# Adding the expert biases on the vector engine instead of the tensor engine, in a two-layer attention and mixture-of-experts kernel

## The chip, the cores and the metric

The program runs on one core of one Trainium2 chip. The metric is the device time of one execution in microseconds (us), as the median of several runs. A profiled execution has its own time, and inside it a span, from the first to the last instruction that the profile shows. The engines are named as in the profile: PE (matrix products), PEld (its weight loads), DVE (vector), ACT (scalar), POOL (GpSimd) and SP (which starts transfers).

## The reference

Two layers run one after the other on 2 x 1024 rows of 256 numbers. Each is a gated cross attention (16 heads over 77 context rows) and a gated mixture of 8 experts. A router picks 2 experts for a row in layer 0 and 4 in layer 1. Only the experts matter here. Cut to that:

```
# layer 0, for each expert e:
h = relu(x @ W1[e] + b1[e])            # 256 -> 1024
y = h @ W2[e] + b2[e]                  # 1024 -> 256
out = out + y * w[:, :, None]
# layer 1, for each expert e:
gate_up = x @ gate_up_proj[e].T + gate_up_proj_bias[e]    # 256 -> 2 x 512
gate = min(gate, 7);  up = clip(up, -7, 7)
h = (up + 1) * (gate * sigmoid(1.702 * gate))             # 512 wide
y = h @ down_proj[e].T + down_proj_bias[e]                # 512 -> 256
```

The matrix products of the experts are made from operands that are each split into a high and a low part, three products for each pair (high x high, high x low, low x high), so that the sum has nearly full single precision.

## The kernel before

The kernel is written by hand, engine by engine, with semaphores. Nothing reorders it: each engine goes through its instructions in the order of the code, and `need(engine, semaphore, count)` makes it stop until another instruction has counted the semaphore up. An instruction that stops holds up all that stands behind it on its engine.

The span has these stages: attention of layer 0 (38 to 215 us), the routing table and the first weights (to 260), the experts of layer 0 (to 573), keys and values of layer 1, attention of layer 1 (605 to 786), its table, the experts of layer 1 (823 to 1234), and the final weighted sums.

In the expert stages the routed rows lie in memory sorted by expert, in tiles of 128 rows: 39 tiles in layer 0 and 71 in layer 1. All engines step over the tiles in a software pipeline (`expert_steps`: three single steps, a loop of eight steps a round, and the remainder). In the step of tile t, PE does this, in this order (`experts` of PE, lines 1397 to 1488):

- in layer 1 only, the first two transposes of the hidden rows of tile t-1;
- `second_product` of tile t-2 into PSUM bank 5 (24 products of 256 columns in layer 0, 12 in layer 1, and one more, below);
- if t is the first tile of an expert, it waits until POOL has split that expert's weights (`split_done`);
- the other transposes of the hidden rows of tile t-1 into bank 3 (and 4 in layer 0);
- `first_product` of tile t, two halves of 512 columns, into banks 1 and 2, six products each and one more;
- `row_part` of tile t+1, two transposes into bank 0.

The "one more" is the bias. Row by row it has to be added to every output, so a product of a matrix of ones (`ones_r`) with `w_bias` is added to the same PSUM sum. `w_bias` holds the high part of the bias in its first partition, the low part in its second, and zeros in the other 126:

```
pe.matmul(ps[:, 1 + half, :], ones_r[:, :],
          at_slot(w_bias, slot, half * SC, SC), start=False, stop=True
          ).then_inc(hid_ready, 1)
```

ACT copies y of tile t-2 out of bank 5 (line 777), copies the transposed hidden rows of tile t-1 out as their high part `hT_hi` (783), in layer 0 applies Relu to the second half of the first product (789), in layer 1 computes the sigmoid-weighted gate from `gate_s` into bank 6 (799), and copies the transposed input rows of tile t+1 as `xT_hi` (770, `row_part`).

DVE makes the low part `hT_lo` of the hidden rows of tile t-1 (1179). In layer 0 it applies Relu to the first half (1187). In layer 1 it makes for each half `gate_s` (1195), `up_s` (1197) and their product `hid` (1206), which waits for ACT's 799; the low part of the input rows `xT_lo` (1162) stands between them in the second half. At the end `keep_places` copies the row numbers for the scatter (1170), and a register load from `tab` opens the next step (`place_of`, 1156).

POOL waits for y (`y_done`), scatters it to memory (644), and where tile t-1 is the first of its expert it goes on to `split` the next expert's weights into the other of two slots: it starts the load of the biases (509), makes `w_hi` (512), then `w_lo` (516), and starts the load of the raw weights after that. Before attention, POOL splits all biases into high and low parts (582, 585) and SP stores them (451).

## Time and profile before

| what | us |
|---|---|
| median of 3 runs | 1285.67 (1283.5 to 1287.46) |
| the profiled execution's own time | 1287.42 |
| its span | 1285.8 |
| PE busy | 1037.5 (81%) |
| DVE busy | 700.9 (55%) |
| POOL busy | 530.7 (41%) |
| ACT busy | 402.0 (31%) |

Busy time counts an instruction from its start to its end. On PE and DVE an instruction that waits for nothing starts before the one ahead of it has ended, so in the timelines what an instruction costs is the distance from its start to the next start, and not its own duration. In the chain of work that ended last, PE has 69% of the span and DVE 11%.

### The profile page before, as it was taken

The numbers are of one execution on the slowest core, as the hardware profiler recorded it, in microseconds if no ns is written. First come the engines' busy times: TensorE is split into PE (matmuls) and PEld (weight loads), VectorE is DVE, ScalarE is ACT, GpSimd is POOL, SyncE is SP. The second block draws the span as 40 slices with busy tenths as digits, with TensorE's granted clock in tenths as the row PEclk, the third lists the DMA queues.
The fourth block names the chain that finished last, engine by engine and source line by source line (L and its number), as shares of the span: only waits on it lengthen the run. The fifth ranks groups of instructions, "written<-read, shape, count | busy, mean of one in ns | idle before, by whom it ended". The sixth has DMA issues, their size and how long they took to land.

```text
span 1285.8 us, 28958 instructions
## 1 busy us (share of the span) xinstructions
PE 1037.5 (81%) x6610; PEld 925.0 (72%) x6611; DVE 700.9 (55%) x2015; ACT 402.0 (31%) x910; POOL 530.7 (41%) x631
## 2 busy tenths in 40 slices
PE   1799997088969989981889995399999999699930
PEld 1688886078969979981788885288888888588820
DVE  3367775723323323337587885466666666366636
ACT  1244443022313323320354552133333333233310
POOL 5124444735555165423235666153415422552100
PEclk8699997589989999995897997699999999899975
DMA  7001111332303222214122322231311231231147
GB/s 227 9 22 58 52 42 55 133 109 76 124 30 123 79 95 99 99 25 110 50 68 85 100 80 91 87 109 52 115 52 47 107 116 59 95 108 59 38 150 255
DMA packets 62539, 112.17 MB, mean 87 GB/s; under 512 B 19239, under 2 KB 48423, under 8 KB 60244
## 3 DMA queue, kind: packets, MB, share of 16 engines
q0 software_dynamic: 13424, 64.85, 14.0%
q1 hardware_dynamic: 40932, 38.73, 10.7%
q10 hardware_dynamic: 8064, 7.38, 1.7%
q14 instruction: 90, 0.74, 0.2%
q8 instruction: 29, 0.48, 0.2%
HBM read 72.68 MB, written 38.24 MB: 86 GB/s over the span
## 4 chain that ended last, share of the span: by engine, by line
PE 69%; DVE 11%; issue 5%; POOL 5%; DMA 4%; ACT 3%; SPq 1%; POOLq 1%; DVEq 1%; ACTq 0%
PE ps L1293 45%; PE ps L1360 5%; PE ps L1451 5%; PE ps L1424 4%; PE ps L1285 4%; POOL w_lo L516 3%; DMA x<-attended 2%; PE ps L1317 1%; PE ps L1384 1%; POOL w_hi L512 1%; PE ps L1329 1%; DVE xT_lo L1039 1%; PE ps L1440 1%; DVE key_lo L866 1%; DVE xt L904 1%
## 5 line engine op out<-in xcount | busy, mean ns | idle before, releaser
L644 POOL DMA_INDIRECT results<-ysb,y_at x110 | 107.2, 974 | 401.6 <-ACT ysb L777 207.3
L1179 DVE TENSOR_TENSOR hT_lo<-ps,hT_hi 128x512 fp32r<-128x512 f32 x149 | 99.5, 689 | 240.3 <-ACT hT_hi L783 240.3
L1293 PE MATMUL ps<-w_hi,xT_hi 128*128 x440 | 186.6, 424 | 2.9 <-DVE xT_lo L1162 2.9
L1293 PE MATMUL ps<-w_hi,hT_hi 128*128 x596 | 177.6, 298 | 3.5 <-DVE hT_lo L1179 3.5
L1293 PE MATMUL ps<-w_lo,xT_hi 128*128 x440 | 176.5, 401 | 0.0
L1293 PE MATMUL ps<-w_hi,xT_lo 128*128 x440 | 176.3, 401 | 0.0
L1293 PE MATMUL ps<-w_lo,hT_hi 128*128 x596 | 168.3, 282 | 0.0
L1293 PE MATMUL ps<-w_hi,hT_lo 128*128 x596 | 168.0, 282 | 0.0
L516 POOL TENSOR_TENSOR w_lo<-raw,w_hi 128x4096 fp32r<-128x4096 f32 x16 | 143.5, 8972 | 5.0 <-POOL w_hi L512 4.2
L1451 PE MATMUL ps<-ident,probs 128*128 128x128 f32 x596 | 96.9, 277 | 29.8 <-POOL w_lo L516 28.6
L1293 PEld LDWEIGHTS ps<-w_hi,hT_hi 128*128 128x128 f32 x596 | 113.4, 190 | 5.4 <-issue 4.3
L613 POOL DMA_INDIRECT dispatched<-rows,slot_at x96 | 95.9, 999 | 50.7 <-issue 22.7
L1293 PEld LDWEIGHTS ps<-w_lo,hT_hi 128*128 128x128 f32 x596 | 113.8, 191 | 0.0
L1293 PEld LDWEIGHTS ps<-w_hi,hT_lo 128*128 128x128 f32 x596 | 113.5, 190 | 0.0
L1293 PEld LDWEIGHTS ps<-w_hi,xT_lo 128*128 128x128 f32 x440 | 84.4, 192 | 20.5
L1293 PEld LDWEIGHTS ps<-w_hi,xT_hi 128*128 128x128 f32 x440 | 84.6, 192 | 19.9 <-issue 3.9
L777 ACT ACTIVATE ysb<-ps 128x256 f32<-128x256 f32 x110 | 42.4, 385 | 180.0 <-PE ps L1440 180.0
L1293 PEld LDWEIGHTS ps<-w_lo,xT_hi 128*128 128x128 f32 x440 | 85.0, 193 | 15.4
L783 ACT ACTIVATE hT_hi<-ps 128x512 fp32r<-128x512 f32 x149 | 84.9, 595 | 32.2 <-PE ps L1451 32.0
L1451 PEld LDWEIGHTS ps<-ident,probs 128*128 128x128 f32 x596 | 70.7, 143 | 31.6 <-POOL w_lo L516 18.5
L594 POOL TENSOR_TENSOR rs<-mv,eps_col 128x1 f32<-128x1 f32 x64 | 12.2, 191 | 188.6 <-DVE mv L1079 179.8
L1162 DVE TENSOR_TENSOR xT_lo<-ps,xT_hi 128x256 fp32r<-128x256 f32 x110 | 46.1, 419 | 80.4 <-ACT xT_hi L770 80.4
(187 smaller groups left out, 2280.5 us busy)
## 6 DMA issues: line engine op xcount, KB each, us to landing
raw<-in_weights POOLq DMA_DIRECT2D x17, 2048.0 KB
xm<-dispatched SPq DMA_DIRECT2D x110, 132.0 KB
raw<-results SPq DMA_DIRECT2D x16, 512.0 KB, 4.7
attended<-x ACTq DMA_DIRECT2D x32, 128.0 KB, 1.7
ysb<-results SPq DMA_DIRECT2D x16, 256.0 KB, 2.8
xt<-in_x SPq DMA_DIRECT2D x16, 128.0 KB, 2.1
x2in<-attended SPq DMA_DIRECT2D x16, 128.0 KB, 2.1
x<-attended SPq DMA_DIRECT2D x16, 128.0 KB, 5.3
```

Source lines behind the costliest of these rows:

```text
L516: pool.tensor_tensor(w_lo[:, slot, :], raw[:, :], w_hi[:, slot, :].bitcast(F32), ALU.subtract).then_inc(split_done, 1)
L613: pool.indirect_dma_start(out=dispatched[l], out_offset=bass.IndirectOffsetOnAxis(ap=slot_at[:, Z.slot, k:k + 1], axis=0), in_=rows[:, Z.s ...
L644: pool.indirect_dma_start(out=results[l], out_offset=bass.IndirectOffsetOnAxis(ap=y_at[:, t.slot8:t.slot8 + 1], axis=0), in_=y[:, t.slot8, ...
L777: act.activation(y[:, y_t.slot8, :], ps[:, 5, 0:D], ACT.Copy).then_inc(y_done, 1)
L783: act.activation(hT_hi[:, h * SC:(h + 1) * SC], ps[:, 3 + h, :], ACT.Copy).then_inc(hT_hi_done, 1)
L1162: dve.tensor_tensor(xT_lo[:, :], ps[:, 0, 0:D], xT_hi[:, :].bitcast(F32), ALU.subtract).then_inc(mT_lo_done, 1)
L1179: dve.tensor_tensor(hT_lo[:, h * SC:(h + 1) * SC], ps[:, 3 + h, :], hT_hi[:, h * SC:(h + 1) * SC].bitcast(F32), ALU.subtract).then_inc(hT_ ...
L1285: mm = pe.transpose(ps[:, bank, c * P:(c + 1) * P], src[:, c * P:(c + 1) * P], ident[:, :])
L1293: mm = pe.matmul(out, lhs, rhs, start=start and n == 0 and m == 0, stop=stop and n == len(terms) - 1 and m == 2)
L1360: mm = pe.matmul(ps[:, 7, at:at + SPAN * DV], probsT[:, c * P:(c + 1) * P], v_blocks[:, bass.ds(batch, 1), c, :].rearrange("p a n -> p (a ...
L1424: pe.matmul(ps[:, 1 + half, :], ones_r[:, :], at_slot(w_bias, slot, half * SC, SC), start=False, stop=True).then_inc(hid_ready, 1)
L1451: mm = pe.transpose(ps[:, 3 + c // 4, c % 4 * P:(c % 4 + 1) * P], hid[:, c * P:(c + 1) * P], ident[:, :])
```

## The change

The products with `ones_r` are taken out of PE. `w_bias` now holds the bias itself, unsplit and repeated in all 128 partitions: `split` loads it by a transfer that broadcasts one row of the input. What split and stored the biases at the start goes, and so do the memset of `w_bias` and `ones_r`.

DVE adds the biases when it reads the products. In layer 0 it writes both halves of `hid` as product plus bias, without Relu. Relu is applied when ACT copies the transposed rows out (`hT_hi`), and again in the instruction that makes `hT_lo`, which now takes the maximum with zero before it subtracts. In layer 1 DVE first writes product plus bias into PSUM bank 7 (`h_sum`), waits for that with the semaphore `sum_done`, and makes `gate_s` and `up_s` from it. The copy of y moves from ACT to DVE, behind `hT_lo`, with the bias added. To find the slot of the biases DVE loads the expert of each tile from `tab`. PE waits in layer 1 for `sum_done` instead of `up_done` before it writes bank 1 or 2 again.

The core of the diff, DVE first, then PE and POOL:

```
@@ DVE, experts, step @@
+                    for tile in (t, y_t):
+                        if tile and tile.c not in experts_of:
+                            experts_of[tile.c] = dve.value_load(
+                                tab[0:1, EXPERT, bass.ds(tile.at, 1)], min_val=0, max_val=E - 1)
...
-                            dve.tensor_tensor(
-                                hT_lo[:, h * SC:(h + 1) * SC], ps[:, 3 + h, :],
-                                hT_hi[:, h * SC:(h + 1) * SC].bitcast(F32), ALU.subtract
-                            ).then_inc(hT_lo_done, 1)
+                            if l == 0:
+                                dve.scalar_tensor_tensor(
+                                    out=hT_lo[:, cols], in0=ps[:, 3 + h, :], scalar=0.0,
+                                    in1=hT_hi[:, cols].bitcast(F32), op0=ALU.max,
+                                    op1=ALU.subtract).then_inc(hT_lo_done, 1)
...
+                    if y_t:
+                        need(dve, y_scattered[y_t.slot8], y_count(l, y_t))
+                        need(dve, y_ready, y_t.at + (MBASE[l] + 1))
+                        dve.tensor_tensor(y[:, y_t.slot8, :], ps[:, 5, 0:D],
+                                          bias(y_t, WIDE, D), ALU.add).then_inc(y_done, 1)
                     if t and l == 0:
...
-                        need(dve, hid_ready, t.at * 2 + 1)
-                        dve.tensor_scalar(hid[:, 0:SC], ps[:, 1, :], 0.0, None, ALU.max
-                                          ).then_inc(hid_dve, 1)
+                        for h, done in enumerate((hid_dve, hid_act)):
+                            need(dve, hid_ready, t.at * 2 + (h + 1))
+                            dve.tensor_tensor(hid[:, h * SC:(h + 1) * SC], ps[:, 1 + h, :],
+                                              bias(t, h * SC, SC), ALU.add).then_inc(done, 1)
                     if t and l == 1:
...
-                            dve.tensor_scalar(gate_s[:, half], ps[:, 1 + h, 0:GH], 7.0, None,
+                            need(dve, up_done, T)
+                            dve.tensor_tensor(h_sum, ps[:, 1 + h, :], bias(t, h * SC, SC),
+                                              ALU.add).then_inc(sum_done, 1)
+                            need(dve, sum_done, T + 1)
+                            dve.tensor_scalar(gate_s[:, half], h_sum[:, 0:GH], 7.0, None,
@@ PE, first_product and second_product @@
-                            need(pe, up_done, T * 2 + (half - 1))
+                            need(pe, sum_done, T * 2 + (half - 1))
...
-                        pe.matmul(ps[:, 1 + half, :], ones_r[:, :],
-                                  at_slot(w_bias, slot, half * SC, SC), start=False, stop=True
-                                  ).then_inc(hid_ready, 1)
...
-                    pe.matmul(ps[:, 5, 0:D], ones_r[:, :], at_slot(w_bias, slot, WIDE, D),
-                              start=False, stop=True).then_inc(y_ready, 1)
@@ POOL, split @@
-                pool.dma_start(w_bias[0:2, slot, :].bitcast(F32), split_bias[:, bass.ds(e, 1), :]
-                               .rearrange("h a n -> h (a n)")).then_inc(bias_loaded, 16)
+                pool.dma_start(w_bias[:, slot, :], a["biases"][bass.ds(e, 1), :].partition_broadcast(P)
+                               .rearrange("p a n -> p (a n)")).then_inc(bias_loaded, 16)
```

Two places show what the change does to the order. The first is DVE in one step of layer 1, in the single steps ahead of the loop. TENSOR_LOAD fills a register from `tab`, ISA and REGISTER_ALU are register and semaphore work of the sequencer, `probs` is the memory under `hid`, `gate_s` and `up_s`, and `ysb` is the memory under y. Before:

```order
L1156 TENSOR_LOAD tab
L1156 ISA x2
L1179 TENSOR_TENSOR hT_lo<-ps,hT_hi 128x512
L1195 TENSOR_SCALAR probs<-ps 128x256
L1197 TENSOR_SCALAR probs<-ps 128x256
L1206 SCALAR_TENSOR_TENSOR probs<-probs,ps 128x256
```

Now, at the same place:

```order
L1128 TENSOR_LOAD tab
L1128 ISA x2
L1159 TENSOR_LOAD tab
L1159 ISA x2
L1171 TENSOR_TENSOR hT_lo<-ps,hT_hi 128x512
L1177 ISA
L1177 TENSOR_TENSOR ysb<-ps,w_bias 128x256
L1193 REGISTER_ALU
L1193 ISA
L1193 TENSOR_TENSOR ps<-ps,w_bias 128x512
L1196 TENSOR_SCALAR probs<-ps 128x256
L1198 TENSOR_SCALAR probs<-ps 128x256
```

A second register load stands ahead of `hT_lo`, and the y copy and the 512-wide sum stand between `hT_lo` and the first `gate_s`. The second half of the step gets a sum of its own.

The second place is ACT in one step of layer 0's loop. Before:

```order
L777 ACTIVATE ysb<-ps 128x256
L257 REGISTER_ALU
L783 ACTIVATE hT_hi<-ps 128x512 x2
L257 REGISTER_ALU
L789 ACTIVATE probs<-ps 128x512
```

Now:

```order
L760 ACTIVATE hT_hi<-ps 128x512
L254 REGISTER_ALU
L760 ACTIVATE hT_hi<-ps 128x512
L254 REGISTER_ALU x2
L752 ACTIVATE xT_hi<-ps 128x256
```

The copy of y and the Relu of the second half are gone from ACT; both are now DVE's.

## Rows read from the trace of the kernel before

**Rows 1.** Busy time by stretch: start:end, length, PE, PEld, DVE, ACT, POOL, granted clock.

```profile
823.00:1234.00 411.00, 396.12 (x2341) 343.41 (x2341) 241.18 (x639) 137.68 (x355) 151.04 (x94) 0.98 0.24 77
```

**Rows 2.** Chain of work that ended last: start us, us, what.

```profile
61.72 0.14 issue
...
513.78 2.86 PE ps L1293 x24
...
543.10 2.86 PE ps L1293 x24
...
1011.20 1.44 PE ps L1293 x12
...
1055.15 1.43 PE ps L1293 x12
```

**Rows 3.** Timeline of PE and ACT, layer 1: start us, us, engine, line, what.

```profile
1012.47 0.28 PE L1440 MATMUL ps<-w_bias,ones_r 128*128 x1
...
1012.59 0.38 PE L1451 MATMUL ps<-ident,probs 128*128 128x128 f32 x2
...
1014.22 0.40 PE L1424 MATMUL ps<-w_bias,ones_r 128*128 x1
...
1014.45 0.39 PE L1293 MATMUL ps<-w_hi,xT_hi 128*128 x1
...
1016.08 0.38 PE L1285 MATMUL ps<-ident,xm 128*128 128x128 f32 x2
...
1016.50 0.39 ACT L770 ACTIVATE xT_hi<-ps 128x256 fp32r<-128x256 f32 x1 [1.00 <-PE ps L1285]
```

**Rows 4.** Timeline of DVE over one step of layer 1.

```profile
1066.77 0.41 DVE L1206 SCALAR_TENSOR_TENSOR probs<-probs,ps 128x256 f32<-128x256 f32 x1
1067.30 0.15 DVE L1170 CAST y_at<-xm 128x1 uint32 x1
1068.72 0.69 DVE L1179 TENSOR_TENSOR hT_lo<-ps,hT_hi 128x512 fp32r<-128x512 f32 x1 [1.27 <-ACT hT_hi L783]
1069.68 0.42 DVE L1195 TENSOR_SCALAR probs<-ps 128x256 f32<-128x256 f32 x1 [0.26 <-PE ps L1424]
1070.02 0.41 DVE L1197 TENSOR_SCALAR probs<-ps 128x256 f32<-128x256 f32 x1
1070.63 0.42 DVE L1206 SCALAR_TENSOR_TENSOR probs<-probs,ps 128x256 f32<-128x256 f32 x1 [0.20 <-ACT ps L799]
1071.31 0.42 DVE L1195 TENSOR_SCALAR probs<-ps 128x256 f32<-128x256 f32 x1 [0.25 <-PE ps L1424]
...
1072.31 0.41 DVE L1206 SCALAR_TENSOR_TENSOR probs<-probs,ps 128x256 f32<-128x256 f32 x1
1072.66 0.15 DVE L1170 CAST y_at<-xm 128x1 uint32 x1
```

**Rows 5.** Timeline of ACT and DVE in one step of layer 0.

```profile
502.20 0.39 ACT L777 ACTIVATE ysb<-ps 128x256 f32<-128x256 f32 x1 [2.40 <-PE ps L1440]
502.58 1.09 ACT L783 ACTIVATE hT_hi<-ps 128x512 fp32r<-128x512 f32 x2
...
503.21 1.29 DVE L1179 TENSOR_TENSOR hT_lo<-ps,hT_hi 128x512 fp32r<-128x512 f32 x2 [2.89 <-ACT hT_hi L783]
```

**Rows 6.** Timeline of DVE, an instruction and one that waits for it.

```profile
17.14 0.30 DVE L856 TENSOR_SCALAR kT<-ps,bk 128x77 f32<-128x77 f32 x1
17.47 0.20 DVE L859 CAST kT_hi<-kT 128x77 fp32r<-128x77 f32 x1
```

**Rows 7.** Timeline of DVE, a register load ahead of an instruction.

```profile
823.66 0.15 DVE L1170 CAST y_at<-xm 128x1 uint32 x1 [0.56 <-issue]
```

**Rows 8.** Who waited for whom: us in total, times, longest.

```profile
PE ps L1451 <- POOL w_lo L516: 28.6, 4, 10.6
```

**Rows 9.** Busy time of PE by stretch: start:end, length, busy (count), granted clock.

```profile
312.00:316.00 4.00, 1.08 (x9) 1.00 0.00 0
...
1106.00:1107.00 1.00, 0.00 (x0) 0.50 0.00 0
```

More of the change, by code:

```diff
@@ L177, in build_program @@
         hT_lo = sb("hT_lo", [P, WIDE], R32)
-        b_hi, b_lo = [t[:, 0:BPART] for t in (hT_hi, hT_lo)]
         xm = sb("xm", [P, 4, ROW])
@@ L447, in _ @@
                 sp.dma_start(idle_part(k), idle_rows).then_inc(zeros_stored, 16)
-            for part, t in enumerate((b_hi, b_lo)):
-                sp.wait_ge(bias_split, part + 1)
-                sp.dma_start(split_bias[part].rearrange("e n -> (e n)").rearrange(
-                    "(p n) -> p n", p=P), t.bitcast(F32)).then_inc(bias_stored, 16)
             with sp.Fori(0, NT // 4 - 1) as j:
@@ L528, in _ @@
             make(pool.memset(idle_rows, 0.0))
-            make(pool.memset(w_bias[:, :, :].bitcast(F32), 0.0))
             make(pool.memset(flat_v[:, :, :, :], 0.0))
@@ L573, in _ @@
             make(pool.memset(probs[:, :, FLAT:], 0.0))
-            make(pool.tensor_copy(ones_r[:, :], ones[:, :]))
             all_made()
@@ L783, in step @@
                             act.activation(hT_hi[:, h * SC:(h + 1) * SC], ps[:, 3 + h, :],
-                                           ACT.Copy).then_inc(hT_hi_done, 1)
-                    if t and l == 0:
-                        need(act, hT_ready, t.at * 2)
-                        need(act, hid_ready, t.at * 2 + 2)
-                        act.activation(hid[:, SC:WIDE], ps[:, 2, :], ACT.Relu
-                                       ).then_inc(hid_act, 1)
+                                           ACT.Relu if l == 0 else ACT.Copy
+                                           ).then_inc(hT_hi_done, 1)
                     if t and l == 1:
@@ L1171, in keep_places @@
                                     xm[:, t.slot, bass.ds(place + D, 1)]).then_inc(y_at_done, 1)
+                experts_of, stretch = {}, []
                 def step(j, s):
@@ L1175, in step @@
                     place = place_of(n) if n else None
+                    y_t = row_tile(l, j, s, 2)
+                    bias = lambda tile, c0, n: w_bias[
+                        :, bass.ds(experts_of[tile.c] & 1, 1), c0:c0 + n].rearrange(
+                            "p a n -> p (a n)")
+                    if not stretch or stretch[-1] is not j:
+                        stretch.append(j)
+                        experts_of.clear()
+                    for tile in (t, y_t):
+                        if tile and tile.c not in experts_of:
+                            experts_of[tile.c] = dve.value_load(
+                                tab[0:1, EXPERT, bass.ds(tile.at, 1)], min_val=0, max_val=E - 1)
@@ L1421, in first_product @@
                              at_slot(w_hi, slot, k * WIDE + half * SC, SC),
-                             at_slot(w_lo, slot, k * WIDE + half * SC, SC)) for k in range(KD)],
-                            stop=False)
-                        pe.matmul(ps[:, 1 + half, :], ones_r[:, :],
-                                  at_slot(w_bias, slot, half * SC, SC), start=False, stop=True
-                                  ).then_inc(hid_ready, 1)
+                             at_slot(w_lo, slot, k * WIDE + half * SC, SC)) for k in range(KD)]
+                            ).then_inc(hid_ready, 1)
                 halves = KH[l] // 4
@@ L1437, in second_product @@
                          at_slot(w_hi, slot, W2AT + k * D, D),
-                         at_slot(w_lo, slot, W2AT + k * D, D)) for k in range(KH[l])],
-                        stop=False)
-                    pe.matmul(ps[:, 5, 0:D], ones_r[:, :], at_slot(w_bias, slot, WIDE, D),
-                              start=False, stop=True).then_inc(y_ready, 1)
+                         at_slot(w_lo, slot, W2AT + k * D, D)) for k in range(KH[l])]
+                        ).then_inc(y_ready, 1)
                 def hidden_transposes(t, cols):
@@ L1540 @@
         "gates": np.concatenate([i["g_xattn"], i["g_ffn"]]),
-        "biases": biases.reshape(P, -1), "weights": w,
+        "biases": biases, "weights": w,
     }
```

40 lines of the change are left out of this document (15 added, 25 removed).

## The prediction
> **What bounds the kernel now.** I read the busy times of the stages first, then the chain of work that ended last, then the timeline of single steps. In layer 1's experts PE is busy for 396.1 of 411 us, and DVE for only 241 [rows 1]. The chain runs along PE's products, tile after tile, at a fixed distance: from 1011.20 to 1055.15 are eight steps of layer 1, 5.49 us each, and from 513.78 to 543.10 four steps of layer 0, 7.33 us each [rows 2]. So both expert stages are PE's. The exceptions are four waits of PE for the split weights, 28.6 us in all, the longest 10.6 [rows 8]. By the splits that stand in the chain, three of them are in layer 0 and one is in layer 1.
>
> A low busy share of DVE does not mean that it has room. In layer 1 PE, ACT and DVE pass each tile around, and what counts is the length of that round. In the step shown, DVE stands still before `hT_lo` (1.27 us, for ACT's `hT_hi`), and for about 0.25 us before each `gate_s`, for PE's products [rows 4]. The round is nearly closed as it is.
>
> **What PE loses.** A bias product of 512 columns takes 0.23 us from its start to the next start (1014.22 to 1014.45), one of 256 columns 0.12 (1012.47 to 1012.59) [rows 3]. Per tile that is 2 x 0.23 + 0.12 = 0.58 us, in 39 and in 71 tiles. PE's step becomes 6.75 us in layer 0 and 4.91 in layer 1.
>
> **Layer 0.** DVE's step there is `hT_lo` twice (1.29 us [rows 5]), y, two 512-wide adds, `xT_lo` and a small copy. At 0.69 us for 512 wide and 0.42 for 256 [rows 4], that is 1.29 + 0.42 + 1.38 + 0.42 + 0.15 = 3.66 us of 6.75, so PE stays the bound and its 0.58 us a step is gained. The maximum inside `hT_lo` costs nothing that I can find a row for; I take the duration of the plain form, and at twice that DVE would still be within the step.
> What is lost is at the splits. POOL starts a split only after it has scattered y of the tile before, and y now comes later. Before, ACT had y at 502.20 + 0.39 = 502.59. Now it stands behind both `hT_lo`, which start at 503.21 and take 0.60 us each from start to start (1.29 less 0.69), so it is done at 503.21 + 1.20 + 0.42 = 504.83, 2.24 us later [rows 5]. ACT no longer has y ahead of `hT_hi`, which could give back up to 0.38 us, but the transposes end just there, so I count nothing. Where PE waits for a split, those 2.24 us are added: 3 x 2.24 = 6.7. The steps that PE runs while POOL is splitting gain nothing either, as PE only waits longer. A split is longer than a step, since PE waited up to 10.6 us for one that had been under way [rows 8]. I estimate one such step for a long wait and two for each shorter one, five in all. So layer 0: 34 x 0.58 = 19.7 gained, less 6.7, gives **-13.0**, between -20 (y's delay hidden) and -8 (a bias transfer, now 655 KB instead of 10, that lands up to 1.5 us after `w_hi` at each of the three).
>
> **Layer 1.** Here the round grows. I start at the end of the second `hid` of a tile and follow the code. To the transposes on PE 0.14 (as for another pair of transposes that waits for DVE [rows 2]); from their start to ACT's copy 0.42 (1016.08 to 1016.50 [rows 3]); from `hT_hi` to `hT_lo` 0.63 (502.58 to 503.21 [rows 5]); from `hT_lo` to y 0.60; from y, 256 wide, to the first sum 0.34 (as 1069.68 to 1070.02 [rows 4]). `gate_s` now waits for the sum: its 0.69 plus 0.03, as 17.14 + 0.30 to 17.47 [rows 6], so 0.72. Then from `gate_s` to `hid` 0.95 (1069.68 to 1070.63), to the second sum 0.34, again 0.72, from `gate_s` to the second `hid` 1.00 (1071.31 to 1072.31), and its own 0.41 [rows 4]. The sum is 0.14 + 0.42 + 0.63 + 0.60 + 0.34 + 0.72 + 0.95 + 0.34 + 0.72 + 1.00 + 0.41 = 6.27 us. No row has DVE writing a 512-wide sum from PSUM to PSUM; the nearest is `hT_lo`, and I take its 0.69.
> The register loads are beside this. One load ahead of an instruction left DVE idle for 0.56 us [rows 7]. Two, behind the small copy, which starts 0.35 us after `hid` (1072.31 to 1072.66), end about 1.15 to 1.2 us after the round's start, just when `hT_hi` is there too (0.14 + 0.42 + 0.63 = 1.19). A third load in one step of eight adds 0.56 / 8 = 0.07. I take 0.10 for both: **6.37 us a step, 0.88 more than now**. PE, with 4.91 us of work, then waits twice a step, about 0.9 us for the first `hid` and 0.5 for the second, and its saving is worth nothing here.
> Of 71 steps I count 69, as two pass while PE waits for the one split; the later y and the longer steps change that wait by up to 2 us either way, and I take nothing. So layer 1: 69 x 0.88 = **+60.7**.
>
> **The rest.** At the start POOL loses a memset of `w_bias` and the split of the biases, and SP two stores, but the first products wait for a transfer and not for POOL, so nothing is gained; 0 to -1 us.
>
> **The sum.** -13.0 + 60.7 = +47.7 us. The profiled execution took 1287.42 (span 1285.8), which becomes 1335.1; from the median, 1285.67, the forecast is **1333 us**.
>
> **Rivals.**
> (a) The wait between sum and `gate_s` costs nothing. Then both distances of 0.72 are 0.60, as between instructions that don't wait: 69 x 0.24 = 17 us less, 1317. Rows 6 speak against it: the waiting instruction starts 0.03 us after the end of the other, while in rows 4 starts lie 0.34 apart at a duration of 0.42. The Trainium skill, page "VectorE: DVE Perf Modes", section "The DRAIN you can't avoid", says that an instruction of this engine waits for the one ahead to drain anyway, so that a semaphore between them adds nothing. The trace does not agree: 0.34 against 0.42 without a wait. Chance 0.07.
> (b) The sequencer's work shows. Each add has register work ahead of it. In rows 4 the small copy starts 0.35 us after `hid` in one step and 0.53 in the other, so such work can cost 0.18. At three adds a step that is 0.54 x 69 = 37 us, up to 1370. Against it: it can run while the instruction ahead executes. Chance 0.15.
> (c) PE's clock falls in layer 1, because PE now stops twice a step. At 0.50 instead of 1.00 its 4.91 us become 9.8, 3.4 more than the round; in a fifth of the steps that is about +50 us, 1380 and beyond. Against it: with 1.08 us of work in 4 us the granted clock was still 1.00, and 0.50 was seen after some five us of idle time [rows 9]. The Trainium skill, page "TensorE: Matmul & The Clock Gate", section "A second HAM failure mode: psum-queue depth-cycling", says that short idle times between groups of products, again and again, can make the clock swing between its levels; no stretch of layer 1 before has such gaps. Chance 0.05.
> (d) Part of the round is hidden, so that a step takes 5.7 to 6.1 us: 1287 to 1315. It would need `hT_lo` to start before the second `hid` is through PE and ACT, which the code forbids, or distances that are each a tenth shorter. Chance 0.08.
> (e) Faster than before: only DVE's own starts bound layer 1, with the 1.19 us through PE and ACT hidden. They are 0.35 + 0.60 + 0.34 + 0.72 + 0.95 + 0.34 + 0.72 + 1.00 = 5.02 us, under the present 5.49: 69 x -0.47 = -32, with layer 0 1285.7 - 13 - 32 = 1241. The point that decides is a step of 5.49 + 13.0 / 69 = 5.68 us; below it the change wins. Chance 0.05.
>
> **Chances and range.** The forecast, 1322 to 1350, has 0.60, (a) 0.07, (b) 0.15, (c) 0.05, (d) 0.08, (e) 0.05. A range from 1308 to 1365 takes in the forecast, (a), most of (b) and a little of (d), some 0.8 in all. Faster by over 0.3% (about what a measurement of this kernel can tell from no change) is (e), 0.05; within 0.3% is the lowest part of (d), 0.03; slower is the rest, 0.92.
>
> **What would show it.** In the new profile layer 1's chain should go from `hid` through two transposes, `hT_hi`, `hT_lo`, y, sum, `gate_s` and so on, at 6.3 to 6.5 us a step, with DVE before PE in that stretch of the chain; layer 0's steps should be 6.75 us apart, and its three waits for `w_lo` longer by two to four us each. A step of layer 1 near 4.9 us, or PE still without gaps there, would make the forecast wrong as (e); gaps on DVE that no engine explains would be (b); a granted clock under 0.9 in layer 1 would be (c).

## The result and the profile after

| what | before | after |
|---|---|---|
| median of 4 runs each, us | 1285.95 (1283.5 to 1287.46) | 1371.11 (1367.54 to 1373.93) |
| ratio | | 1.0663, 95% interval 1.0633 to 1.0693 |
| span of the profiled execution | 1285.8 | 1369.3 |

The change makes the kernel 6.6% slower. The forecast was 1333 us with a range from 1308 to 1365: the direction is right, and the time is 6 us above the range.

The chain's shares before, from its page:

```profile
PE 69%; DVE 11%; issue 5%; POOL 5%; DMA 4%; ACT 3%; SPq 1%; POOLq 1%; DVEq 1%; ACTq 0%
```

Busy time and the chain's shares, from the page of after:

```profile
PE 1033.7 (75%) x6280; PEld 886.4 (65%) x6281; DVE 840.2 (61%) x2306; ACT 350.5 (26%) x761; POOL 526.3 (38%) x627
...
PE 41%; DVE 24%; issue 12%; DVEq 6%; POOL 6%; DMA 5%; ACT 5%; SPq 1%; POOLq 1%; ACTq 0%
```

DVEq is DVE's sequencer, which loads registers and handles semaphores, and issue is time in which the engine of the chain waited for nothing that the profile shows. Issue and DVEq together went from 6% to 18%. In layer 1 these pieces lie between DVE's instructions, as the chain further down shows. Layer 1's experts, by stretch, with the columns of [rows 1]:

```profile
814.00:1319.00 505.00, 409.67 (x2128) 319.49 (x2128) 350.70 (x852) 119.81 (x284) 150.77 (x94) 0.97 0.21 70
```

The stretch took 411 us [rows 1] and takes 505, while the granted clock is nearly the same (0.98, now 0.97). From its first product to the last transfer out of it, it grew by 93.6 us. Layer 0 went the other way. The chain there, which answers to its part of [rows 2]:

```profile
508.12 2.88 PE ps L1294 x24
...
521.66 2.88 PE ps L1294 x24
```

Two steps take 13.54 us, so one takes 6.77, against 7.33. The keys of layer 1, which follow these experts, start at 564.95 instead of 574.26, 9.3 us earlier. Together: 93.6 - 9.3 = 84.3 us, where the span grew by 83.5; all the rest is worth -0.8.

**A step of layer 1.** DVE's timeline in after, which answers to [rows 4] (the sum is the 512-wide `TENSOR_TENSOR` from `ps` to `ps`, `gate_s` and `up_s` are the two `TENSOR_SCALAR` behind it, and `hid` is L1207):

```profile
1091.24 0.41 DVE L1207 SCALAR_TENSOR_TENSOR probs<-probs,ps 128x256 f32<-128x256 f32 x1
1091.73 0.15 DVE L1142 CAST y_at<-xm 128x1 uint32 x1
1093.38 0.69 DVE L1171 TENSOR_TENSOR hT_lo<-ps,hT_hi 128x512 fp32r<-128x512 f32 x1 [1.50 <-ACT hT_hi L760]
1093.99 0.42 DVE L1177 TENSOR_TENSOR ysb<-ps,w_bias 128x256 f32<-128x256 f32 x1
1094.32 0.69 DVE L1193 TENSOR_TENSOR ps<-ps,w_bias 128x512 f32<-128x512 f32 x1
1095.05 0.42 DVE L1196 TENSOR_SCALAR probs<-ps 128x256 f32<-128x256 f32 x1
1095.39 0.41 DVE L1198 TENSOR_SCALAR probs<-ps 128x256 f32<-128x256 f32 x1
1096.02 0.42 DVE L1207 SCALAR_TENSOR_TENSOR probs<-probs,ps 128x256 f32<-128x256 f32 x1 [0.22 <-ACT ps L771]
1096.36 0.69 DVE L1193 TENSOR_TENSOR ps<-ps,w_bias 128x512 f32<-128x512 f32 x1
...
1098.09 0.41 DVE L1207 SCALAR_TENSOR_TENSOR probs<-probs,ps 128x256 f32<-128x256 f32 x1
```

From one second `hid` (1091.24) to the next (1098.09) it is 6.85 us. Read the distances against the forecast: `hT_lo` to y 0.61 (0.60 forecast), y to sum 0.33 (0.34), sum to `gate_s` 0.73 (0.72), `gate_s` to `hid` 0.97 (0.95), on to the second sum 0.34 (0.34), second sum to second `hid` 1.73 (1.72). One distance is off: from `hid` to `hT_lo` it is 2.14, where the forecast has 0.41 + 0.14 + 0.42 + 0.63 + 0.10 = 1.70.

What stands there shows in the chain of after at a turn of the loop (L1128 is the load of the place, L1159 that of an expert):

```profile
1057.19 0.31 DVEq L1128
...
1057.91 0.30 DVEq L1159
...
1058.62 0.31 DVEq L1159
...
1059.33 0.08 DVE hT_lo L1171
```

The first load starts at 1057.19, the second at 1057.91 and the third at 1058.62: 0.72 us each. They run one after the other and hold `hT_lo` back. In this turn of eight tiles the distances from `hT_lo` to `hT_lo` are 6.56, 7.67, 7.35, 6.89, 6.57, 6.71, 6.85 and 6.57 us, 55.2 in all, 6.90 on average. The two long ones are those with three loads ahead of `hT_lo`, as the code has them: the first step of the loop, behind the branch, and the second, where the register of y's tile isn't there yet either. The third load makes them 1.10 and 0.78 us longer than the shortest step.

Who waited for whom, over both expert stages of after:

```profile
PE ps L1447 <- DVE probs L1207: 81.2, 101, 2.0
...
PE ps L1447 <- POOL w_lo L507: 34.6, 5, 13.4
...
DVE hT_lo L1171 <- issue: 26.0, 11, 2.5
```

PE now waits for `hid`, a row that the kernel before did not have among its long ones. The waits for the split weights went from 28.6 us in four [rows 8] to 34.6 in five: in layer 0 from 17.9 to 27.3, in layer 1 from 10.7 to 7.3.

### The profile page after: what moved, and what is told of

Its sections match the earlier page's. It is cut to its first block, busy times and chain, and to the rows that moved or that the text cites. A ratio compares the mean times of both kernels' runs of the same rounds, so it can differ in the third digit from the quotient of the medians.

```text
span 1369.3 us, 29204 instructions
## 1 busy us (share of the span) xinstructions
PE 1033.7 (75%) x6280; PEld 886.4 (65%) x6281; DVE 840.2 (61%) x2306; ACT 350.5 (26%) x761; POOL 526.3 (38%) x627
## 4 chain that ended last, share of the span: by engine, by line
PE 41%; DVE 24%; issue 12%; DVEq 6%; POOL 6%; DMA 5%; ACT 5%; SPq 1%; POOLq 1%; ACTq 0%
PE ps L1294 26%; DVE ps L1193 6%; PE ps L1361 5%; PE ps L1447 4%; POOL w_lo L507 3%; DVE probs L1196 3%; PE ps L1286 2%; DVEq L1159 2%; ACT ps L771 2%; DMA x<-attended 2%; DVE probs L1198 2%; DVEq L1128 2%; DVE probs L1207 1%; PE ps L1318 1%; PE ps L1330 1%
## 5 line engine op out<-in xcount | busy, mean ns | idle before, releaser
L1447 PE MATMUL ps<-ident,probs 128*128 128x128 f32 x596 | 106.6, 294 | 118.0 <-DVE probs L1207 81.2
L1294 PE MATMUL ps<-w_hi,xT_hi 128*128 x440 | 190.3, 432 | 2.9 <-DVE xT_lo L1134 2.6
L1294 PE MATMUL ps<-w_hi,hT_hi 128*128 x596 | 180.5, 303 | 3.8 <-DVE ysb L1177 3.8
L1447 PEld LDWEIGHTS ps<-ident,probs 128*128 128x128 f32 x596 | 66.7, 145 | 148.2 <-DVE probs L1207 100.7
L1166 DVE SCALAR_TENSOR_TENSOR hT_lo<-ps,hT_hi 128x512 fp32r<-128x512 f32 x78 | 50.6, 687 | 143.6 <-ACT hT_hi L760 143.6
L771 ACT ACTIVATE ps<-probs 128x256 f32<-128x256 f32 x142 | 55.1, 388 | 287.6 <-DVE probs L1196 287.6
L1171 DVE TENSOR_TENSOR hT_lo<-ps,hT_hi 128x512 fp32r<-128x512 f32 x71 | 49.1, 692 | 121.1 <-ACT hT_hi L760 95.1
L1193 DVE TENSOR_TENSOR ps<-ps,w_bias 128x512 f32<-128x512 f32 x142 | 98.3, 692 | 6.6 <-PE ps L1294 6.3
```

Source lines behind the costliest of these rows:

```text
L771: act.activation(ps[:, GLU_BANK, half], gate_s[:, half], ACT.Gelu_apprx_sigmoid).then_inc(glu_done, 1)
L1166: dve.scalar_tensor_tensor(out=hT_lo[:, cols], in0=ps[:, 3 + h, :], scalar=0.0, in1=hT_hi[:, cols].bitcast(F32), op0=ALU.max, op1=ALU.subt ...
L1171: dve.tensor_tensor(hT_lo[:, cols], ps[:, 3 + h, :], hT_hi[:, cols].bitcast(F32), ALU.subtract).then_inc(hT_lo_done, 1)
L1193: dve.tensor_tensor(h_sum, ps[:, 1 + h, :], bias(t, h * SC, SC), ALU.add).then_inc(sum_done, 1)
L1294: mm = pe.matmul(out, lhs, rhs, start=start and n == 0 and m == 0, stop=stop and n == len(terms) - 1 and m == 2)
L1447: mm = pe.transpose(ps[:, 3 + c // 4, c % 4 * P:(c % 4 + 1) * P], hid[:, c * P:(c + 1) * P], ident[:, :])
```

## The experiments

Theory **L**: the register loads ahead of `hT_lo` (two a step, three at two steps of a turn) are what the forecast undersized. Rivals: the loads are hidden, and what is missing is the register work ahead of the three adds (**R**); PE's clock after its gaps (**C**); and for layer 0 the transfers of the widened biases. Ratios are to runs of the kernel before on the same chip, whose medians lay between 1285.3 and 1287.1 us; in brackets is the 95% interval.

**a_fewer_loads: one load a step instead of two.** The value of `place_of`, the same number, serves as the next tile's expert.

```
                     place = place_of(n) if n else None
+                    if n:
+                        experts_of[n.c] = place
```

> DVE takes a tile's slot from the register that it loads a step earlier for the scatter, so a step has 1.4 register loads instead of 2.25. Theory L (the loads stand ahead of hT_lo and hold it up after hT_hi is there, about 0.44 us a step of layer 1): a step of layer 1 falls from 6.86 to about 6.4 us, the time from 1371 to about 1341. Theory R (the missing part is the register work ahead of the three adds, the loads are hidden): no change, 1371.

Measured: 1364.87 us, ratio 1.0617 (1.0576 to 1.0657). Some 6 us less than after, not 30. The interval overlaps that of after, so the time alone would not tell it from R's 1371; in the trace the stage, from the first `hT_lo` to the last, is 7.9 us shorter. DVE's timeline shows where the gain went:

```profile
1087.46 0.41 DVE L1209 SCALAR_TENSOR_TENSOR probs<-probs,ps 128x256 f32<-128x256 f32 x1
...
1089.04 0.69 DVE L1173 TENSOR_TENSOR hT_lo<-ps,hT_hi 128x512 fp32r<-128x512 f32 x1 [0.93 <-ACT hT_hi L760]
1089.64 0.41 DVE L1179 TENSOR_TENSOR ysb<-ps,w_bias 128x256 f32<-128x256 f32 x1
1090.21 0.70 DVE L1195 TENSOR_TENSOR ps<-ps,w_bias 128x512 f32<-128x512 f32 x1
```

`hid` to `hT_lo` is 1.58, the forecast's round without loads (1.60). But y to sum is now 0.57 instead of 0.33: the register work ahead of the sum, hidden before, now shows. A plain step takes 6.52. So L's mechanism holds ahead of `hT_lo` and R's work appears behind it; neither theory had both.

**b_y_first** moves y's add ahead of `hT_lo`, and **c_both** is a and b together.

```
+                    if y_t:
+                        ...
+                        dve.tensor_tensor(y[:, y_t.slot8, :], ps[:, 5, 0:D],
+                                          bias(y_t, WIDE, D), ALU.add).then_inc(y_done, 1)
                     if h_t:
                         for h in range(halves):
```

> On DVE y stands ahead of hT_lo, in both layers, all loads kept. Theory L: in layer 1 the loads and y are now both done before hT_lo and nothing is won there, as the loads already fill that time; in layer 0 POOL starts its splits about 2.2 us earlier, three or four waits shorter: about 1363. Theory R: in layer 1 DVE has spare time ahead of hT_lo, y leaves the round there and a step falls by 0.33 us as well, 69 x 0.33 = 23: about 1340.

> Fewer loads and y first together. Theory L: 0.44 for the loads and 0.33 for y, which now fits into the time freed, a step of layer 1 near 6.1 us, and the earlier splits of layer 0: about 1310. Theory R: as y first alone, about 1340.

Measured: b 1373.25, ratio 1.0682 (1.0602 to 1.0762); c 1359.56, ratio 1.0575 (1.0526 to 1.0625). No theory had these times: for b L said 1363 and R 1340, for c 1310 and 1340. R's gain from y did not come: in layer 1 of b `hT_lo` to `hT_lo` is 6.67 us in plain steps and 8.0 and 7.56 in the two long ones, 9 us more over the stage. In layer 0 of b the keys start at 557.07 against 564.95, since POOL gets y earlier, as L had it; so b's gain of 7.9 there was eaten by layer 1.

**f_third_load: one more load a step**, of a number that is not used.

```
+                    if t:
+                        dve.value_load(tab[0:1, EXPERT, bass.ds(t.at, 1)], min_val=0,
+                                       max_val=E - 1)
                     if h_t:
```

> One more register load at the start of each step on DVE, its value not used. Theory L: 0.56 us more in each of layer 1's 71 steps and nothing in layer 0, where DVE has room: about 1411. Theory R: the loads are hidden, 1371 to 1380.

Measured: 1432.51, ratio 1.1143 (1.1077 to 1.1208), 61 us more than after, and more than L said. That the loads are hidden, as R has it, is out. A plain step took 7.2 to 7.4, 0.6 more for a load. The turn took 10.8 to 11.0; its chain:

```profile
1082.87 0.06 DVEq L299
1082.93 2.74 issue
```

Behind the loop's branch (L299) the sequencer stood for 2.74 us; after has 0.24 at the same place. The chain doesn't say what it waited for. The DMA queue of kind "instruction" carried more, as the pages of after and of f say (packets, MB, share):

```profile
q14 instruction: 92, 0.75, 0.2%
```

```profile
q14 instruction: 128, 1.05, 0.3%
```

In f one of these packets, of 8 KB, starts 1.0 us behind the branch each of the seven times that the loop goes back (here at 1083.87), and the pause is there each time; where the loop ends, at 1342.32, there is neither. After has packets behind most of its branches too, 0.4 to 0.6 us behind at several, but none at 1.0, and no such pause. This points to the loading of instructions; no run separates it. Layer 0 was unchanged (keys at 563.56), as DVE has room there.

**g_no_slot: no register load for the biases, and no register work in the adds.** Every add reads a fixed slot of zeros, so the biases are missing from the result; the bias transfers go to the other slot.

```
                     bias = lambda tile, c0, n: w_bias[
-                        :, bass.ds(experts_of[tile.c] & 1, 1), c0:c0 + n].rearrange(
-                            "p a n -> p (a n)")
...
+                        :, 0:1, c0:c0 + n].rearrange("p a n -> p (a n)")
```

> The expert biases are left out: every add reads a fixed slot of zeros, so DVE needs no expert register, no extra loads and no register work for the adds; the same adds and sums run, and the broadcast transfers go to the other slot. Theory T (what was missing in the forecast is DVE's sequencer: two register loads of 0.66 us and the register work ahead of hT_lo and the first sum, three loads at each turn of the loop, and the fall of PE's clock behind that): a step of layer 1 is 6.3 us, the turn of the loop costs little, the granted clock stays at 1.00 there, 1371 - 69 x 0.6 = 1330. Theory S (the adds themselves are dearer than their rows): 1360 or more.

Measured: 1328.29, ratio 1.0319 (1.0290 to 1.0349). DVE's timeline:

```profile
1063.50 0.41 DVE L1200 SCALAR_TENSOR_TENSOR probs<-probs,ps 128x256 f32<-128x256 f32 x1
...
1065.07 0.69 DVE L1164 TENSOR_TENSOR hT_lo<-ps,hT_hi 128x512 fp32r<-128x512 f32 x1 [0.93 <-ACT hT_hi L761]
1065.68 0.41 DVE L1170 TENSOR_TENSOR ysb<-ps,w_bias 128x256 f32<-128x256 f32 x1
1066.05 0.70 DVE L1186 TENSOR_TENSOR ps<-ps,w_bias 128x512 f32<-128x512 f32 x1
```

Every step is 6.33 us, those at the turn too, against 6.27 for the round in the forecast without its allowance for loads. From the first `hT_lo` to the last it is 452.6 us; the kernel before took 398.3, after 490.4. So of after's +92.1, **54.3 are the round itself and 37.8 the slot's loads and register work**. g's time is 42.8 us under that of after; the other 5 lie outside these steps, most of them ahead of layer 1's experts.

**h_busy_turn: PE kept busy at the turn.** Eight products of 512 columns that nobody reads fill its gap there.

```
+                    if l == 1 and j is not None and s == 4:
+                        for _ in range(8):
+                            pe.matmul(ps[:, 4, :], ...)
```

> The changed kernel, and PE runs 8 products of 512 columns into an unused bank in the second step of each turn of layer 1's loop, where it stood idle for 1.96 us. Theory C (this idle time is what takes PE's clock to its lower level, and the slow products make the next two steps 0.8 and 0.3 us longer): the clock stays at 1.00 at the turns, 8 turns x 1.0 us, 1371 - 8 = 1363. If the clock costs nothing: 1371 to 1373.

Measured: 1371.55, ratio 1.0655 (1.0614 to 1.0696), and the long steps were 7.69 and 7.35 as in after. So C falls. In after the clock had fallen at some turns and not at others, as two stretches show (before the last two figures stands the granted clock); the third is h's at the turn of the second:

```profile
1055.00:1063.00 8.00, 6.06 (x33) 4.50 (x32) 5.22 (x13) 1.68 (x4) 8.00 (x1) 1.00 0.07 17
...
1007.00:1011.00 4.00, 3.81 (x17) 3.57 (x18) 2.30 (x7) 0.42 (x2) 1.84 (x2) 0.57 0.24 64
```

```profile
1005.00:1009.00 4.00, 4.00 (x24) 3.17 (x23) 1.88 (x7) 0.99 (x2) 2.27 (x2) 1.00 0.26 103
```

In the second it was mostly at the lower level (1.2 GHz), in the first and in h at 2.4 throughout, and the steps are equally long in all three: PE has the room. That eight more products a turn cost nothing says the same.

**i_no_sums: layer 1 without the two sums of a step** (it reads the products directly, so its first-product biases are missing).

```
-                            dve.tensor_tensor(h_sum, ps[:, 1 + h, :], bias(t, h * SC, SC),
-                                              ALU.add).then_inc(sum_done, 1)
```

> The biases of layer 1's first product are left out: gate_s and up_s read the products directly, without the 512-wide sum and the wait for it; all loads stay. Theory T: 2 x 0.72 us less a step of layer 1, 6.9 to about 5.5 us, 69 x 1.44 = 99: about 1272, under the kernel before. Theory S: the sums hide behind other work, a smaller gain, 1310 or more.

Measured: 1271.81, ratio 0.9881 (0.9844 to 0.9917), most steps of 5.13 to 5.3 us with the loads still in them. The two sums, which the next `gate_s` waits for, put layer 1 on DVE's side: the rest of the change is a gain of 1.2%.

**o_load_in_wait: the same number of loads, one of them elsewhere.** The next tile's expert is loaded while DVE waits for ACT's gate.

```
                             if h == 0:
+                                if n and not (j is not None and s == 10):
+                                    experts_of[n.c] = dve.value_load(
+                                        tab[0:1, EXPERT, bass.ds(n.at, 1)], min_val=0,
+                                        max_val=E - 1)
```

> The changed kernel, with the vector engine's load of the next tile's expert number moved from the head of the step, ahead of the residue, into the wait for the gate of the step before (between up_s and the product hid of the first half), in layer 1 and for seven of the eight tiles of a loop turn. The number of loads, the register work and everything else stay. Theory L (a load costs because of its place: ahead of the residue, it keeps DVE's queue for 0.66 us in a stretch in which only some 1.5 us are free): the load now runs beside up_s (0.41 us) and the wait of 0.22 us for the gate, so it costs 0.05 to 0.1 us there and takes 0.3 to 0.6 us off the way from hid to hT_lo; steps of 6.85 and 6.57 become 6.3 to 6.4, over some 60 steps -24 us: 1371 - 24 = 1347. Theory N (what costs is the number of loads and register instructions, wherever they stand in the queue): the same steps as the changed kernel, 1371.

Measured: 1364.27, ratio 1.0606 (1.0584 to 1.0627). DVE's timeline:

```profile
1085.05 0.41 DVE L1198 TENSOR_SCALAR probs<-ps 128x256 f32<-128x256 f32 x1
1085.69 0.42 DVE L1211 SCALAR_TENSOR_TENSOR probs<-probs,ps 128x256 f32<-128x256 f32 x1 [0.22 <-ACT ps L771]
...
1087.82 0.42 DVE L1211 SCALAR_TENSOR_TENSOR probs<-probs,ps 128x256 f32<-128x256 f32 x1
...
1089.40 0.69 DVE L1171 TENSOR_TENSOR hT_lo<-ps,hT_hi 128x512 fp32r<-128x512 f32 x1 [0.88 <-ACT hT_hi L760]
1090.01 0.41 DVE L1177 TENSOR_TENSOR ysb<-ps,w_bias 128x256 f32<-128x256 f32 x1
1090.57 0.70 DVE L1193 TENSOR_TENSOR ps<-ps,w_bias 128x512 f32<-128x512 f32 x1
```

A load stands between the first two rows now, and `hid` still comes 0.64 us after `up_s`, against 0.63 in after (1095.39 to 1096.02): there it is free. `hid` to `hT_lo` went from 2.14 to 1.58. So theory N, that only the number counts, falls for the load; in time only 7 us came out, not 24. The reason is that of a: y to sum is 0.56, not 0.33, and a plain step 6.52. Without a surplus of loads ahead of `hT_lo`, the sequencer reaches the adds' register work only when `hT_lo` goes, and that work is then on the path: the first register instruction for the sum (L1193) starts at 1090.38 here, behind y's start, and in the step of after shown above at 1093.80, ahead of y. The turn, with two loads, is still 7.9.

**Layer 0 alone.** In the next runs DVE's and ACT's work in layer 1 is that of the kernel before, and PE adds the biases there. `e_layer0_y_first` has y's add ahead of `hT_lo`, and a second transfer a split, in both layers, that spreads the biases:

```
+                pool.dma_start(w_add[2:P, slot, :], a["biases0"][bass.ds(e, 1), :]
+                               .partition_broadcast(P - 2).rearrange("p a n -> p (a n)")
+                               ).then_inc(bias_loaded, 16)
...
-                            stop=False)
+                            stop=l == 0)
+                        if l == 1:
+                            mm = pe.matmul(ps[:, 1 + half, :], ones_r[:, :], ...
```

`j_layer0_clean` drops that transfer in layer 1 and moves the first two to the program's start; `k_layer0_clean_y_last` is j with y's add behind `hT_lo`.

> The kernel before, with the change in layer 0 alone and y ahead of hT_lo on DVE: in layer 1 PE adds the biases as before. Theory T: layer 0 gains 9.1 us as in the changed kernel and 7.4 us more for the earlier y, layer 1 as before: 1286 - 16.5 = about 1270. If layer 0's gain came with a price elsewhere: 1280 or more.

> The change is made in layer 0 alone, with y's add ahead of the residue, as in e_layer0_y_first. The broadcast of an expert's biases to 126 partitions has a semaphore of its own; the splits of layer 1 issue the small DMA alone, and the broadcasts of the first two experts are issued at the program's start instead of behind the attention stage, where they lay beside the stores that precede the expert rows. Theory T (what layer 0 gained less than forecast, and what layer 1 lost, are transfers of this broadcast that the wait for w_lo ends on): the wait step of layer 1, 21.2 us with the broadcast and 16.4 without, is back at about 16.4 (-4.8); the first product of layer 0 starts about 2 us earlier; the three or four waits for w_lo in layer 0 lose up to 2.3 us each at first and partly come back. In all 1280.7 - 4.8 - 2.0 = 1274, down to 1270. Theory S (the waits are the split's own work on GpSimd, whose start is set by the tiles' end and not by the transfer): no change in layer 0, 1280.7 - 4.8 = 1276.

> As j_layer0_clean, but y's add stands behind the residue hT_lo on the vector engine, as in the changed kernel, so layer 0 has the changed kernel's order of work with the cheaper transfers, and layer 1 is the kernel before. The step of layer 0 should be 6.77 us as in the changed kernel. The prediction's sum for layer 0 alone (-13.0) would give 1286 - 13 = 1273 if the transfers were what it lacked (theory T); if the waits grow because the tiles come faster (theory S), -9.1 to -10 stays and the time is 1276 to 1277. Against j_layer0_clean it should be about 7 us longer if the two orders differ by what the changed kernel and b_y_first showed in layer 0, 7.4 us; then it comes out at 1281 to 1283.

Measured: e 1280.72, ratio 0.9950 (0.9933 to 0.9967); j 1278.37, 0.9943 (0.9924 to 0.9962); k 1288.15, 1.0008 (0.9991 to 1.0025). e missed theory T's 1270 and came out at its other figure, 1280 or more; j lies above both of its theories (1274, 1276), and k above all of its figures (1273 to 1283). The one long step of layer 1, which waits for its split, took 16.42 us before, 21.18 in e, 16.35 in j and 16.38 in k, as theory T said. Layer 0 did not gain by it. POOL's timeline in k:

```profile
335.46 0.58 POOL L518 DMA_DIRECT2D w_bias<-split_bias  x1 [2.69 <-issue]
336.10 0.56 POOL L511 DMA_DIRECT2D w_bias<-in_biases  x1
...
341.04 9.04 POOL L531 TENSOR_TENSOR w_lo<-raw,w_hi 128x4096 fp32r<-128x4096 f32 x1 [0.72 <-DMA w_bias<-in_biases]
```

The second issue (0.64 us from the first to it) and the wait for its transfer (0.72 us idle before `w_lo`, 0.28 in after) lengthen POOL's chain for a split by 1.08 us, and PE waits for that chain, though this is not the whole difference: k's long steps are 16.96, 24.76 and 17.01 us, those of after 15.14, 22.93 and 15.49, so 1.5 to 1.8 more. The transfers at the program's start came with a later start of the experts, a harm that no run separates further: POOL's first work on the attention's rows began at 39 to 40 us, against 33.6 in e, and the first `xT_lo` of the experts came 1.8 (k) to 3.8 us (j) later.

**l_layer0_one_dma and m_layer0_one_dma_y_last** have one transfer a split: in layer 0 the two stored rows go to all 128 partitions, in layer 1 into two partitions, and layer 1's bias products contract over these two (here those of the first product; that of the second likewise).

```
-                            mm = pe.matmul(ps[:, 1 + half, :], ones_r[:, :],
-                                           at_slot(w_bias, slot, half * SC, SC), start=False,
+                            mm = pe.matmul(ps[:, 1 + half, :], ones_r[0:2, :],
+                                           at_slot(w_bias[0:2], slot, half * SC, SC), start=False,
```

> The change in layer 0 alone, y's add ahead of the residue, with one bias transfer a split: in layer 0 the two stored rows of an expert go to all 128 partitions in one DMA (both rows hold the exact biases there), in layer 1 the small DMA into partitions 0 and 1, on which TensorE's bias products now contract. Theory P (GpSimd's chain for a split, its DMA issues and waits ahead of w_lo, is the path at the split waits, so the second DMA and its wait cost what they take, and the early broadcasts of j_layer0_clean only came in the way of the attention's loads): layer 0 is that of b_y_first, whose keys began at 557.1 us against 574.3 before, and layer 1 is that of the kernel before, so 1286.2 - 17.2 = 1269, with waits for w_lo as in b_y_first (steps of 13.3, 20.6 and 14.1 us). Theory Q (the second DMA costs nothing and the difference of e_layer0_y_first to b_y_first is the state of the queues at the first rows): layer 0 stays at -12.4 as in e_layer0_y_first and only layer 1's 4.8 comes back, 1276.

> As l_layer0_one_dma, but with y's add behind the residue, the changed kernel's order: the prediction's layer 0 alone. The changed kernel's keys began 9.3 us earlier than before, so theory P gives 1286.2 - 9.3 = 1277; with the second DMA costing nothing (theory Q) it is k_layer0_clean_y_last less that kernel's 4 us late start, 1284. Against l_layer0_one_dma it is 7 to 8 us longer if the order of y and the residue is what separates the two in layer 0.

Measured: l 1347.32, ratio 1.0471 (1.0447 to 1.0495); m 1348.16, 1.0480 (1.0457 to 1.0503). Both far outside every expectation, but not by layer 0, where the keys start at 561.72 and 567.02. Layer 1's step is 6.54 us instead of 5.49. PE's timeline of l, columns as in [rows 3]:

```profile
1106.94 0.28 PE L1321 MATMUL ps<-w_hi,hT_lo 128*128 x1
1107.15 0.38 PE L1471 MATMUL ps<-w_bias,ones_r 2*128 x1
1107.45 0.44 PE L1483 MATMUL ps<-ident,probs 128*128 128x128 f32 x2
...
1108.90 0.40 PE L1321 MATMUL ps<-w_hi,xT_lo 128*128 x1
1109.23 0.50 PE L1453 MATMUL ps<-w_bias,ones_r 2*128 x1
1109.66 0.50 PE L1321 MATMUL ps<-w_hi,xT_hi 128*128 x1
```

Layer 0 of all these runs, from the first tile's `xT_lo` to the keys, since the start itself differs by up to 6 us:

| run | y's add | transfers a split | us |
|---|---|---|---|
| before | (on PE) | one, narrow | 314.1 |
| after | behind `hT_lo` | one | 304.9 |
| m | behind | one | 305.8 |
| k | behind | two | 310.7 |
| b | ahead | one | 297.2 |
| l | ahead | one | 299.9 |
| e | ahead | two | 299.6 |
| j | ahead | two, the first ones early | 302.2 |
| n, below | ahead | one | 300.5 |

With y's add behind `hT_lo` the second transfer costs 4.9 us (m and k), as theory P had it. With it ahead it costs nothing that shows (l and e): l's keys are 12.5 us earlier than before, which is theory Q's figure, and not P's 17.2. Why the second transfer is free there, and why b stays 2.7 us ahead of l, is open. y's place is worth 5.9 us between m and l and 7.8 between after and b.

**n_layer0_zero_rows** undoes that narrowing alone: the bias products contract over all 128 partitions, with zeros below the first two.

```
-                            mm = pe.matmul(ps[:, 1 + half, :], ones_r[0:2, :],
+                            mm = pe.matmul(ps[:, 1 + half, :], ones_r[:, :],
...
+            make(pool.memset(ones_r[:, :].bitcast(F32), 0.0))
...
+            make(pool.tensor_copy(ones_r[0:2, :], ones[0:2, :]))
```

> l_layer0_one_dma with one thing undone: the bias products of layer 1 contract on all 128 partitions again, as in the kernel before, and the operand that held ones has them in its first two partitions and zeros in the others, so that what the broadcast leaves there counts for nothing. Theory K (the step of 6.54 us in layer 1 against 5.49 comes from the contraction over 2 partitions: its bias products stood 0.43 and 0.30 us where those over 128 take 0.23 and 0.12, and the product before each was also longer by 0.1): the step is back at 5.49, layer 1 takes 398 to 400 us, and the time is that of the kernel before less layer 0's 12.5: 1286.2 - 12.5 = 1274. Theory M (the step comes from something else that the kernel changed, the memory that the slot's partitions hold or the transfers): it stays at 6.54 and the time at 1347.

Measured: **1274.12, ratio 0.9908 (0.9893 to 0.9923)**, as theory K said; its long step in layer 1 is 16.68 us. Its timeline of PE, where the bias product stands between the two rows of each pair:

```profile
1056.89 0.40 PE L1323 MATMUL ps<-w_hi,xT_lo 128*128 x1
...
1057.37 0.39 PE L1323 MATMUL ps<-w_hi,xT_hi 128*128 x1
...
1060.74 0.28 PE L1323 MATMUL ps<-w_hi,hT_lo 128*128 x1
...
1060.97 0.38 PE L1485 MATMUL ps<-ident,probs 128*128 128x128 f32 x2
```

From the product before a 512-wide bias product to the one behind it: 0.48 us with 128 partitions, 0.76 with 2 (1108.90 to 1109.66). So each of three bias products costs about 0.3 us more when it is narrow, most of the 1.05 a step. n is the fastest version here that adds all biases, 0.9% under the kernel before: the change in layer 0 alone, y ahead of `hT_lo`, one transfer a split.

## Why the prediction came out as it did

**What bounds the kernel, and the sign.** Right. PE's saving is worth nothing in layer 1, because the round through PE, ACT and DVE sets the step: by h PE has room for eight more products a turn, and by i the step falls to 5.2 us when the two sums go.

**The round of layer 1.** Right term by term: g, without slots, has 6.33 us in every step (6.27 forecast). The 54.3 us over the stage are as close to 69 x (6.27 - 5.49) = 53.8 partly by luck: the plain steps cost some 2.5 us more than that, and the step that waits for the split and the one behind it took 21.6 us together, 2.1 less than before.

**The register loads: this step failed.** I took 0.10 us a step for them, 6.9 us, with the argument that two loads end just when `hT_hi` is there. Runs after and g differ by 37.8 us, 0.54 a step. The two loads don't end with `hT_hi`: in the step shown `hT_lo` starts 1.73 us after the end of `hid`, where the forecast has 1.19 and g 1.16. Two sizes were wrong. The idle time of [rows 7] gave 0.56 for a load, but that load had started beside `xT_lo` (822.70, `xT_lo` at 822.67), and only its rest showed as idle time; from one load to the next it is 0.72 (1057.19, 1057.91), and they don't overlap. And the small copy ahead of them starts up to 0.49 us after `hid`, where I took 0.35. Where a step has three loads, it is 1.10 and 0.78 us longer (7.67 and 7.35 against 6.57); I had spread 0.56 over eight steps for one such step where a turn has two. All this is 31 of the 38 us missed. Rival (b), the sequencer's work up to 1370, described this, though by another item: it put the work before the adds. a and o show that both items stand one behind the other, so that removing one uncovers the other. Plain steps differ, 6.57 against 6.85, by the same kind of work: in a short one (`hid` 1077.96, small copy 1078.29, `hT_lo` 1079.82) the copy comes 0.16 us earlier and `hT_lo` another 0.12, and the long one has two more register instructions there.

**Layer 0.** The step is 6.77, forecast 6.75. The gain is 9.3 us at the keys, not 13.0, within the bounds of -20 to -8. By the distances of `xT_lo`: 35 steps gained 18.8 (19.7 forecast from 34), and the three that wait for a split lost 4.2, 2.9 and 2.5, 9.6 in all, where I had 6.7. The first split that PE waits for ends at the same moment in both. Before and after:

```profile
305.91 8.96 POOL L516 TENSOR_TENSOR w_lo<-raw,w_hi 128x4096 fp32r<-128x4096 f32 x1 [0.28 <-POOL w_hi L512]
```

```profile
305.76 8.87 POOL L507 TENSOR_TENSOR w_lo<-raw,w_hi 128x4096 fp32r<-128x4096 f32 x1 [0.28 <-POOL w_hi L503]
```

They end at 314.87 and 314.63, so of 3.6 us by which PE was ahead there only 0.2 was left. The wide bias transfer was not the cause, as `w_lo` waits the same 0.28 us in both at each of the three. y's later place is: with y ahead of `hT_lo`, b's long steps are 13.3, 20.6 and 14.1 us and its keys start 7.9 us earlier. The prediction had that mechanism with 2.24 us a split and undersized it: POOL scatters the y ahead of this split at 298.13 and 298.01 us, while `xT_lo` of the same step starts at 301.91 and 298.91, so y is 2.9 us later in its step. The maximum inside `hT_lo` cost nothing, as forecast (0.69 us in both kernels).

**The wait between sum and `gate_s`**, rival (a). It costs what was forecast: `gate_s` starts 0.73 us after the sum it waits for, while y, which waits for nothing there, starts 0.61 after `hT_lo`, and both sum and `hT_lo` take 0.69. The Trainium skill, page "VectorE: DVE Perf Modes", section "The DRAIN you can't avoid", holds that such a wait adds nothing; the trace doesn't agree: 0.73 against 0.61. **The clock**, rival (c), fell at some turns without any cost, by h. **Rivals (d) and (e)** needed a shorter round, and none came: after's step is 6.90 on average. Of the variants with DVE adding in layer 1 only i, without its sums, got under the deciding step of 5.68, and it was faster than before, as that point says.

## What to carry to other kernels

Work moved from a bound engine to an idle one is paid, as here, by the circuit that the idle one stands in, not by its busy share: count the round from start to start before the move. Count the sequencer's work too, register loads above all, at the place where it stands in the queue; put it where the engine waits anyway, and expect the next bit of such work to come into view. Where only one stage is bound by the engine that is relieved, make the change in that stage alone, and time what it adds to the path of the engine that feeds it: in POOL's split a second transfer cost 4.9 us in one order of DVE's work and nothing that showed in the other.

## What was not expected of the hardware

- A product that contracts over 2 partitions between products over 128 is dearer than one over 128: 0.76 us against 0.48 from the product before to the one behind, 512 columns wide, and 0.51 against 0.23 at 256 (1106.94 to 1107.45 in l, 1060.74 to 1060.97 in n). Over 71 tiles with three such products it cost 73 us (l and n, 1347.32 and 1274.12).
- A register load on DVE took 0.72 us of its queue (after, 1057.19 to 1057.91). One put into a wait of 0.22 us for ACT took nothing there (0.64 against 0.63 us from `up_s` to `hid`).
- Behind a loop's branch DVE's sequencer stood 2.74 us in f_third_load and 0.24 in after, for three more instructions a step. With the pause came a packet of the instruction queue, 1.0 us behind the branch, which after does not have; that this is the cause is not shown.
